# A two-layer recurrent block on one core: stages joined without meetings, the next batch's norm placed in the output projection, int4 tiles scaled before their stage

## The chip, the cores and the metric

The kernel runs on one core of a Trainium2 chip. The core has five engines that work side by side and meet only over semaphores: TensorE (PE, matrix products into PSUM), VectorE (DVE), ScalarE (ACT), GpSimd (POOL) and SyncE (SP, which here only issues loads). The metric is the device time of one execution in microseconds (us).

## The reference

Two layers, each `x = x + s * silu(f)` with a layer norm in front; batch 2, 512 tokens, width 512.

```python
x = hidden                                   # (2, 512, 512)
xn = layernorm(x)
s = mamba2(xn, in_proj, conv, ...)           # 128 heads of 64, state 128, chunks of 128 tokens
g = silu(ffn(xn, ternary gate/up/down * scale per row))      # 512 -> 1792 -> 512
x = x + s * g
xn = layernorm(x)
s = attention(xn, w_qkv, two causal convolutions on q and k, l2 norm, rope, softmax, w_o)
g = silu(ffn(xn, int4 gate/up/down * scale per group of 128 inputs))
x = x + s * g
```

Everything is float32.

## The kernel before

The two batch rows are computed one after the other (`for b in range(NB)`), each as a chain of stages, and all weights stream from HBM in tiles of 128x512. In every stage the five engines run their own hand-written programs.

**Weight tiles.** SP loads a tile into `raw` (`load_tile`, six slots; a slot is free when the tile six before it has been split). ACT rounds it to `w_hi` (`make_hi`, three slots, free when PE has used the tile three before), POOL forms `w_lo`, the rest (`make_lo`), and PE multiplies three times: `w_hi` by the low part of the input, `w_lo` by the high part, `w_hi` by the high part (`split3`, lines 334 to 336). Ternary tiles need no `w_lo`. Int4 tiles of the second FFN have a step ahead: DVE multiplies the integers by a broadcast row of scales, `q_scale`, into `w_f` (`scale_tile`), and ACT and POOL split `w_f`.

**Stages of one batch.** Norm 0 (`ln0_*`), the Mamba projections of B, C and dt (`bc_*`, 16 tiles and a chain of small steps for the decays), the scan (`scan_*`), the first FFN (`ffn_*`, kind 0), norm 1 (`ln1_*`), attention (`att_*`: qkv, convolutions, 32 units of softmax, the output projection of 8 tiles called O here), the second FFN (kind 1), and the store.

**Meetings.** `meet` drains an engine, adds one to a semaphore, and waits until PE, DVE, ACT and POOL have all done so. There are four in each batch: within norm 0, after the scan, within norm 1, and after attention; SP waits for the last of them too before it loads `q_scale`. They let buffers of different stages lie at the same addresses: the FFN's buffers, `xt` (the norm's own copy of the input), `sq`, `w_f` and `q_scale` share space with those of scan and attention.

**The border of the batches.** Behind the second FFN of batch 0, PE forms the mean of the next rows from `xt` (line 507), DVE subtracts it, ACT squares, PE forms the variance (line 476), ACT takes the root, DVE the reciprocal and the product, ACT and DVE the high and low parts `xh` and `xl`, and only then can the first `bc` tile start. ACT issues the store of batch 0 and the loads of the `bc` parameters in between.

**The decays.** Within `bc` ACT stores the decays to HBM, and SP waits for that (`decay_stored`) after it has issued 18 tiles, then loads the decays back, broadcast, and goes on with tile 18.

Of the kernel before, what the change touches and what calls it, by code (L numbers as in the profile page):

```python
# [81 lines left out]
def place_memory(nc, ctx, A):  # L82
# [30 lines left out]
    with ExitStack() as scope:  # L113
# [18 lines left out]
        with ExitStack() as inner:  # L132
            m.dtx = sb("dtx", [P, 11, T], scope=inner)
            m.adt_tok = sb("adt_tok", [P, NC - 1, H], scope=inner)
            m.ea = sb("ea", [P, 1], scope=inner)
# [13 lines left out]
    with ExitStack() as scope:  # L149
# [57 lines left out]
def place_semaphores(nc, ctx):  # L207
# [295 lines left out]
def ln0_pe(pe, m, s, b):  # L503
    pe.wait_ge(s.x_loaded, (b + 1) * 16)
    pe.wait_ge(s.ff_hh, b * 2 * MF + 1)
    for k in range(KX):
        mm = pe.matmul(m.ps[:, LN_MEAN, :], m.mean_w[:, :], m.xt[:, k, :], start=k == 0, stop=k == KX - 1)
    mm.then_inc(s.ln_mm, 1)
    for k in range(KX):
        variance(pe, m, s, b, 0, k)  # L510
    meet(pe, s, b, IN_LN0)


def ln0_act(act, m, s, b):
# [2 lines left out]
    act.wait_ge(s.stored, b * KX * 16 + 1)
    deviation(act, m, s, b, 0)
    meet(act, s, b, IN_LN0)
    bc_prepare(act, m, s)  # L520
    for k in range(KX):
        high_part(act, m, s, b, 0, k)


def ln0_dve(dve, m, s, b):
    dve.wait_ge(s.x_loaded, (b + 1) * 16)
# [8 lines left out]
def ln1_pe(pe, m, s, b):
# [16 lines left out]
def ln1_dve(dve, m, s, b):  # L552
# [153 lines left out]
def bc_act(act, m, s, b):  # L706
# [560 lines left out]
def scan_loads(sp, m, s, b):  # L1267
# [17 lines left out]
    def weights(o, n):  # L1285
        load_tile(sp, m, s, o.at, n, m.A["wf"][n])

    def step(o):
# [5 lines left out]
        if o.first and i == 0:  # L1294
            weights(o, 18)
            weights(o, 19)
        elif o.last and i >= 7:
# [85 lines left out]

def ffn_act(act, m, s, b, kind):
    if kind == 0:
        act.dma_start(m.fs[:, :], m.A["fs"]).then_inc(s.fs_loaded, 16)
# [36 lines left out]
    if kind == 1:  # L1423
        for k in range(KX):
            act.wait_ge(s.fo_x, b * 2 * KX + KX + (k + 1))
            act.dma_start(m.A["out"][bass.ds(b, 1), :, k, :].rearrange("o p t -> p (o t)"),
                          m.xo[:, k, :]).then_inc(s.stored, 16)


def scale_tile(dve, m, s, at, n):  # L1430
# [9 lines left out]
def ffn_dve(dve, m, s, b, kind):  # L1440
    start = Stage(dve, b, kind)
    if kind == 0:
        dve.wait_ge(s.fs_loaded, (b + 1) * 16)
    else:
        for k in range(RING):
            scale_tile(dve, m, s, start.at, start.base + k)
# [795 lines left out]
```

## Time and profile before

| | us |
|---|---|
| median of 3 runs | 2892.9 (2890.89 to 2895.38) |
| profiled execution, its own time | 2893.07 |
| its span, first to last instruction | 2891.3 |
| PE busy | 2705.3 |
| DVE busy | 1977.0 |
| ACT busy | 1465.6 |
| POOL busy | 1412.5 |

Read the busy times as shares of the span first: one engine is close to it and the others are not. Then go to the waits of that engine, which list by instruction what it stood still for, and then to the timeline at the borders of stages. A row of the timeline gives the start, the duration of the group, engine, line, operation, output and inputs, the count, and in brackets the idle time ahead of it and what ended that. `DVEq`, `ACTq`, `SPq` are the engines' instruction queues (waits, drains, issues of DMA).

### The profile page before, as it was taken

How to read it: one execution, taken by the hardware profiler on the slowest of the kernel's cores; microseconds unless marked ns; L12 is line 12 of the kernel's file. 1: busy time of each engine (PE TensorE's matmuls, PEld its weight loads, DVE VectorE, ACT ScalarE, POOL GpSimd, SP SyncE). 2: the span in 40 equal slices, each digit the busy share in tenths (PEclk: the TensorE clock that was granted, in tenths of full speed). 3: DMA queues.
4: the chain of work that ended last, by engine and by line, in shares of the span. 5: the costliest groups of instructions: out<-in, count | busy, mean ns of one | idle time of the engine just before them, and what ended most of it. 6: DMA issues, size and time to landing. Idle time of an engine off the chain costs nothing.

```text
span 2891.3 us, 42591 instructions
## 1 busy us (share of the span) xinstructions
PE 2705.3 (94%) x15406; PEld 2154.7 (75%) x15406; DVE 1977.0 (68%) x3046; ACT 1465.6 (51%) x2996; POOL 1412.5 (49%) x1020
## 2 busy tenths in 40 slices
PE   6899999999989899988978999999999898999888
PEld 4688888888878577657856888888888685776577
DVE  5799999999972441363467999999999624414534
ACT  5455556555545332373365555555555453324633
POOL 2366666666640233354423766666666403343543
PEclk9899999999999899999989999999999898999999
DMA  3344444444425223205523444444444252221064
GB/s 99 109 160 143 146 152 154 146 155 150 143 95 143 76 80 82 61 1 171 167 66 127 150 157 144 143 150 159 143 152 156 87 142 72 80 81 52 12 189 131
DMA packets 163504, 348.96 MB, mean 121 GB/s; under 512 B 19809, under 2 KB 21601, under 8 KB 162657
## 3 DMA queue, kind: packets, MB, share of 16 engines
q1 hardware_dynamic: 156096, 334.57, 36.5%
q10 hardware_dynamic: 7200, 11.68, 1.2%
q8 instruction: 125, 2.05, 0.3%
q14 instruction: 83, 0.67, 0.1%
HBM read 343.15 MB, written 3.01 MB: 120 GB/s over the span
## 4 chain that ended last, share of the span: by engine, by line
PE 77%; DVE 13%; ACT 4%; issue 2%; POOL 2%; DMA 1%; ACTq 0%; DVEq 0%; SPq 0%; POOLq 0%
PE ps L334 14%; PE ps L336 14%; PE ps L335 14%; PE ps L948 4%; PE ps L970 4%; PE ps L971 4%; PE ps L972 4%; PE ps L1347 3%; PE ps L936 3%; PE ps L1348 3%; PE ps L953 3%; PE ps L924 2%; DVE ps L1138 2%; DVE s_tok L1192 1%; POOL Pm L1960 1%
## 5 line engine op out<-in xcount | busy, mean ns | idle before, releaser
L413 POOL TENSOR_TENSOR w_lo<-raw,w_hi 128x512 fp32r<-128x512 f32 x576 | 843.2, 1472 | 750.9 <-ACT w_hi L406 750.6
L406 ACT ACTIVATE w_hi<-raw 128x512 fp32r<-128x512 f32 (+1 forms) x660 | 413.4, 628 | 556.8 <-PE ps L336 280.4
L334 PE MATMUL ps<-xl,w_hi 128*128 128x512 f32 x1472 | 602.9, 410 | 40.5 <-POOL w_lo L413 25.6
L335 PE MATMUL ps<-xh,w_lo 128*128 128x512 f32 x1472 | 582.5, 396 | 0.0
L336 PE MATMUL ps<-xh,w_hi 128*128 128x512 f32 x1472 | 582.5, 396 | 0.0
L1138 DVE TENSOR_TENSOR_SCAN ps<-eL,ident 128x512 f32<-128x512 f32 x256 | 460.7, 1800 | 0.5
L1051 ACT ACTIVATE Xd<-Xk,to_end 128x64 f32<-128x64 f32 x768 | 222.2, 338 | 355.2 <-DVE Xk L1130 355.2
L334 PEld LDWEIGHTS ps<-xl,w_hi 128*128 128x128 f32 x1472 | 282.5, 192 | 106.7 <-issue 36.7
L1250 POOL TENSOR_TENSOR yacc<-yacc,ysq 128x512 f32<-128x512 f32 x112 | 144.6, 1291 | 435.6 <-ACT ysq L1069 435.6
L336 PEld LDWEIGHTS ps<-xh,w_hi 128*128 128x128 f32 x1472 | 281.3, 191 | 60.8
L335 PEld LDWEIGHTS ps<-xh,w_lo 128*128 128x128 f32 x1472 | 282.8, 192 | 57.4 <-issue 3.4
L1162 DVE SCALAR_TENSOR_TENSOR hs<-ps,jp,hs 128x509 f32<-128x509 f32 (+2 forms) x384 | 286.0, 745 | 38.9 <-ACT hs L1029 29.3
L1241 POOL TENSOR_TENSOR Ce<-CT,eC 128x768 f32<-128x768 f32 x128 | 235.9, 1843 | 0.0
L970 PE MATMUL ps<-w_hi,yl 128*128 128x512 f32 x512 | 218.1, 426 | 6.4 <-DVE yl L1152 6.4
L971 PE MATMUL ps<-w_lo,yh 128*128 128x512 f32 x512 | 204.6, 400 | 0.0
L972 PE MATMUL ps<-w_hi,yh 128*128 128x512 f32 x512 | 203.9, 398 | 0.0
L948 PE MATMUL ps<-Mm,Xk 128*64 128x128 f32 x2048 | 184.8, 279 | 9.3 <-DVE Ss L1175 9.3
L413 POOL TENSOR_TENSOR w_lo<-w_f,w_hi 128x512 fp32r<-128x512 f32 x84 | 112.8, 1344 | 140.9 <-ACT w_hi L406 140.9
L1146 DVE TENSOR_TENSOR Mm<-ps,GT 128x512 f32<-128x512 f32 x256 | 175.7, 686 | 4.4
L948 PEld LDWEIGHTS ps<-Mm,Xk 128*64 128x64 f32 x2048 | 119.6, 137 | 56.3 <-issue 56.3
L334 PE MATMUL ps<-q1l,w_hi 128*128 128x512 f32 x384 | 159.2, 415 | 0.0
L336 PE MATMUL ps<-q1h,w_hi 128*128 128x512 f32 x384 | 152.0, 396 | 0.0
(233 smaller groups left out, 4920.3 us busy)
## 6 DMA issues: line engine op xcount, KB each, us to landing
raw<-in_wf SPq DMA_DIRECT2D x576, 256.0 KB, 4.2
eL<-step_decay SPq DMA_DIRECT2D x128, 512.0 KB, 4.2
eC<-chunk_decay SPq DMA_DIRECT2D x128, 384.0 KB, 4.7
raw<-in_wi SPq DMA_DIRECT2D x168, 256.0 KB, 2.7
q_scale<-in_q_scales SPq DMA_DIRECT2D x84, 256.0 KB, 3.5
xt<-in_x ACTq DMA_DIRECT2D x3, 1024.0 KB, 7.9
fx<-in_x ACTq DMA_DIRECT2D x2, 1024.0 KB, 5.3
out_x<-xo ACTq DMA_DIRECT2D x8, 256.0 KB, 2.5
```

Source lines behind the costliest of these rows:

```text
L334: pe.matmul(out, hi, xlo, start=first, stop=False)
L335: pe.matmul(out, lo, xhi, start=False, stop=False)
L336: return pe.matmul(out, hi, xhi, start=False, stop=last)
L406: act.activation(m.w_hi[:, n % RING, :], src, ACT.Copy).then_inc(s.hi_ready, 1)
L413: pool.tensor_tensor(m.w_lo[:, n % RING, :], src, m.w_hi[:, n % RING, :].bitcast(F32), ALU.subtract).then_inc(s.lo_ready, 1)
L948: mm = pe.matmul(out, m.Xk[:, c, r, :], m.Mm[:, k % 2, r, c * P:(c + 1) * P], start=True, stop=c == 0)
L970: pe.matmul(out, m.yl[:, k % 2, cols], hi, start=t == 0, stop=False)
L971: pe.matmul(out, m.yh[:, k % 2, cols], lo, start=False, stop=False)
L972: mm = pe.matmul(out, m.yh[:, k % 2, cols], hi, start=False, stop=t == NT - 1)
L1138: dve.tensor_tensor_scan(m.ps[:, LB, :], m.eL[:, k % 2, r * T:(r + 1) * T], m.ident4[:, :], 0.0, ALU.mult, ALU.add).then_inc(s.scanned, 1)
L1162: dve.scalar_tensor_tensor(m.hs[:, k % 2, 3 - tap:T], m.ps[:, HB, 0:T - (3 - tap)], tile_param(m, o, tap, k), m.hs[:, k % 2, 3 - tap:T], A ...
L1241: pool.tensor_tensor(m.Ce[:, k % 2, :, :], m.CT[:, k % NT, P:T].unsqueeze(1).to_broadcast([P, 2, LATER]), m.eC[:, k % 4, :, :], ALU.mult). ...
```

## The change

All four meetings go. For this, buffers get places of their own: `w_f`, `q_scale` and `sq` move beside the buffers of attention, the FFN's small buffers behind a gap under `oh` and `ol`, `BT`, `jp` and `bcp` to a part of the scan's area, and `xt` is dropped: the input is loaded into `xn` and normed in place. Where a meeting protected a buffer, single waits stand now. Three things move:

- The norm of batch 1 moves into attention of batch 0. Its load and those of the `bc` parameters are issued by ACT at unit 16 of 32; the mean stands ahead of O on PE, the squares after O's first output, the variance ahead of its third, the root after it, and the reciprocal and product on DVE behind the first three int4 tiles. `xh` and `xl` of batch 1 are made at the end of the second FFN. The store of batch 0 goes into the first steps of `bc`.
- `q_scale` is loaded from the end of the q and k norms on, ahead of the int4 tiles on SP, and the first three int4 tiles are scaled, and split, during O.
- SP loads tiles 18 to 21 ahead of its wait for the decays. `fs`, the scales of the first FFN, is loaded once.

```diff
-N_MEET = 4
-(IN_LN0, AFTER_SCAN, IN_LN1, AFTER_ATT) = range(N_MEET)
+UNDER_O = 10700
...
-def meet(eng, s, b, k):
-    eng.drain().then_inc(s.met, 1)
-    eng.wait_ge(s.met, (b * N_MEET + k + 1) * 4)
-    eng.sem_inc(s.meeting_left, 1)
-LN_MEAN, LN_VAR = 0, 1
+LN_MEAN, LN_VAR = 2, 3
...
+def normalise0(dve, m, s, b):
+    inverse_deviation(dve, m, s, b, 0)
+    dve.wait_ge(s.ln_rs, b * 2 + 1)
+    for k in range(KX):
+        dve.wait_ge(s.ln_sq, b * 2 * KX + (k + 1))
+        dve.tensor_tensor(m.xn[:, k, :], m.xn[:, k, :], m.rstd[:, :], ALU.mult).then_inc(s.ln_xn, 1)
...
-FIRST = N_BC + 2
+FIRST = N_BC + RAW
...
-def bc_prepare(act, m, s):
+def bc_prepare(act, m, s, b):
+    act.dma_start(m.xn[:, :, :], m.A["x"][b]).then_inc(s.x_loaded, 16)
...
     for i in range(N_BC + 1):
+        if b and 1 <= i <= KX:
+            store(act, m, s, b - 1, i - 1)
+        if i == G:
+            act.wait_ge(s.stored, b * KX * 16 + 1)
...
 def ffn_pe(pe, m, s, b, kind):
         if f >= 2:
             pe.wait_ge(s.ff_h, o.h + (f - 1))
+        elif kind == 1:
+            pe.wait_ge(s.s2_copied, b * KX + (f + 3))
+            if f == 1 and b + 1 < NB:
+                pe.wait_ge(s.ln_sd, (b + 1) * 2 + 1)
...
 def ffn_act(act, m, s, b, kind):
-        act.dma_start(m.fs[:, :], m.A["fs"]).then_inc(s.fs_loaded, 16)
-        load_x(act, m, b, s.fx_loaded, m.fx)
+        act.wait_ge(s.m_ready, (b + 1) * TILES * 2 + 1)
+        act.dma_start(m.fx[:, :, :], m.A["x"][b]).then_inc(s.fx_loaded, 16)
...
     o = run_stages(act, b, kind, stage)
+    if kind == 1 and b + 1 < NB:
+        act.wait_ge(s.w_used, o.at.tiles + (o.base + N_FFN - 2 + RING))
+        nxt = At(act, b + 1)
+        for k in range(KX):
+            high_part(act, m, s, b + 1, 0, k)
+            if k < 2:
+                make_hi(act, m, s, nxt, k)
...
 def scale_tile(dve, m, s, at, n):
-    dve.wait_ge(s.lo_ready, at.los + (lo_number(n - RING) + RAW + 1))
+    if k >= RING:
+        dve.wait_ge(s.lo_ready, at.los + (lo_number(n - RING) + RAW + 1))
...
 def ffn_dve(dve, m, s, b, kind):
     run_stages(dve, b, kind, stage)
+    if kind == 1 and b + 1 < NB:
+        for k in range(KX):
+            low_part(dve, m, s, b + 1, 0, k)
...
 def att_pe(pe, m, s, b):
+    if b + 1 < NB:
+        pe.wait_ge(s.p_ready, first + N_UNITS)
+        mean0(pe, m, s, b + 1)
     pe.wait_ge(s.o_lo, (b + 1) * MQ + 1)
     for mt in range(KX):
+        if mt == 2 and b + 1 < NB:
+            variance0(pe, m, s, b + 1)
...
 def att_act(act, m, s, b):
     for now, middle, late in in_units((0, 3, 5)):
+        if now == N_UNITS // 2 and b + 1 < NB:
+            act.wait_ge(s.ln_xl, (b + 1) * 3 * KX)
+            act.wait_ge(s.q_final, row + NF + 1)
+            bc_prepare(act, m, s, b + 1)
...
         for half in range(2):
-            if 2 * mt + half + RING < N_WO:
+            if 2 * mt + half + RING < N_WO + RING:
                 make_hi(act, m, s, at, A_WO + 2 * mt + half + RING)
         act.wait_ge(s.w_used, at.tiles + (A_WO + 2 * mt + 2 + RING))
         act.activation(m.s2[:, mt, :], m.ps[:, mt % 2, :], ACT.Copy).then_inc(s.s2_copied, 1)
+        if mt == 0 and b + 1 < NB:
+            squares0(act, m, s, b + 1)
+        if mt == 2 and b + 1 < NB:
+            deviation(act, m, s, b + 1, 0)
...
 def att_dve(dve, m, s, b):
+    if b + 1 < NB:
+        centre0(dve, m, s, b + 1)
+    for k in range(RING):
+        scale_tile(dve, m, s, at, BASE_FFN1 + k)
+    if b + 1 < NB:
+        normalise0(dve, m, s, b + 1)
...
 def ffn_loads(sp, m, s, b, at, kind):
-    for k in range(RAW):
-        load_tile(sp, m, s, at, base + k, m.A["wi0" if kind == 0 else "wi1"][k])
     if kind == 1:
-        sp.wait_ge(s.met, (b * N_MEET + AFTER_ATT + 1) * 4)
+        sp.wait_ge(s.q_final, (b + 1) * NF + 1)
         for k in range(RAW):
             sp.dma_start(m.q_scale[:, k, :], m.A["q_scales"][k:k + 1, :].to_broadcast([P, 512])
                          ).then_inc(s.q_loaded[k], 16)
+    for k in range(RAW):
+        load_tile(sp, m, s, at, base + k, m.A["wi0" if kind == 0 else "wi1"][k])
```

On DVE at the end of batch 0's attention, before (`ol` is the low part of the last attention output, `w_f` a scaled int4 tile, `hf` and `hl` the FFN's hidden rows):

```order
L1907 TENSOR_TENSOR nmax<-row_max,rq 128x2
L1912 RECIPROCAL rs<-p_sum 128x2 x2
L1922 TENSOR_TENSOR ol<-ps,oh 128x512 x2
L1436 TENSOR_TENSOR w_f<-raw,q_scale 128x512 x5
L1458 SCALAR_TENSOR_TENSOR hf<-ps,gs 128x512
L1461 TENSOR_TENSOR hl<-hf,hh 128x512
L1436 TENSOR_TENSOR w_f<-raw,q_scale 128x512 x3
```

And after, the same place:

```order
L1923 TENSOR_TENSOR ol<-ps,oh 128x512 x2
L440 TENSOR_TENSOR xn<-xn,ps 128x512 x4
L1427 TENSOR_TENSOR w_f<-raw,q_scale 128x512 x3
L457 RECIPROCAL rstd<-std 128x512
L518 TENSOR_TENSOR xn<-xn,rstd 128x512 x4
L1427 TENSOR_TENSOR w_f<-raw,q_scale 128x512 x2
L1443 SCALAR_TENSOR_TENSOR hf<-ps,gs 128x512
L1446 TENSOR_TENSOR hl<-hf,hh 128x512
```

The centring stands ahead of the first three scaled tiles, and reciprocal and product between the third and the fourth.

On ACT at the border of the batches, before (`gg` is the FFN's output, `sq` and `std` the norm's, `BT` the first `bc` tile):

```order
L1414 ACTIVATE hh<-hf 128x512
L1421 ACTIVATE gg<-ps 128x512 x4
L1426 DMA out_x<-xo 128x512 x4
L406 ACTIVATE w_hi<-raw 128x512 x3
L460 ACTIVATE sq<-xn 128x512 x4
L449 ACT_TABLE_LOAD
L449 ACTIVATE unused<-eps 128x1
L466 ACTIVATE std<-ps,eps 128x512
...
L485 ACTIVATE xh<-xn 128x512 x4
L713 ACT_TABLE_LOAD
L713 ACTIVATE ea<-alog 128x1
L406 ACTIVATE w_hi<-raw 128x512
```

And after:

```order
L1394 ACTIVATE hh<-hf 128x512
L471 ACTIVATE xh<-xn 128x512
L392 ACTIVATE w_hi<-raw 128x512
L471 ACTIVATE xh<-xn 128x512
L392 ACTIVATE w_hi<-raw 128x512
L471 ACTIVATE xh<-xn 128x512 x2
L1408 ACTIVATE gg<-ps 128x512 x4
L392 ACTIVATE w_hi<-raw 128x512
L700 ACT_TABLE_LOAD
L700 ACTIVATE ea<-alog 128x1
L392 ACTIVATE w_hi<-raw 128x512
L579 ACTIVATE BT<-ps,bcp 128x512
```

The high parts and two split tiles of the next batch stand ahead of `gg`; root, squares and the parameter loads have left this place, and the four stores follow one by one behind `BT`.

## Rows read from the trace of the kernel before

**Rows 1.** The page's busy times.

```profile
PE 2705.3 (94%) x15406; PEld 2154.7 (75%) x15406; DVE 1977.0 (68%) x3046; ACT 1465.6 (51%) x2996; POOL 1412.5 (49%) x1020
```

**Rows 2.** Waits of PE: us in total, times, longest.

```profile
PE ps L334 <- POOL w_lo L413: 25.6, 6, 8.9
...
PE ps L476 <- DVEq L342: 13.4, 2, 6.7
PE ps L334 <- DVE xl L490: 13.0, 2, 6.5
...
PE ps L1347 <- DVEq L342: 1.8, 2, 0.9
```

**Rows 3.** Timeline of PE, batch 0 (start, us, then what): last unit, O, second FFN.

```profile
1294.41 0.98 PE L1691 MATMUL ps<-PT,vtok 128*64 128x128 f32 x12
1296.81 0.50 PE L334 MATMUL ps<-ol,w_hi 128*128 128x512 f32 x1 [1.42 <-DVE ol L1922]
...
1328.42 0.77 PE L334 MATMUL ps<-xl,w_hi 128*128 128x512 f32 x1 [8.94 <-POOL w_lo L413]
...
1342.33 0.40 PE L334 MATMUL ps<-hl,w_hi 128*128 128x512 f32 x1
```

**Rows 4.** Timeline of PE, the same border in batch 1.

```profile
2765.20 0.76 PE L334 MATMUL ps<-xl,w_hi 128*128 128x512 f32 x1 [8.85 <-POOL w_lo L413]
...
2777.60 0.40 PE L334 MATMUL ps<-hl,w_hi 128*128 128x512 f32 x1
```

**Rows 5.** Timelines of SP, DVE and POOL at that border of batch 0.

```profile
1320.17 3.76 SPq L2003 DMA_DIRECT2D q_scale<-in_q_scales  x6
...
1325.52 0.69 DVE L1436 TENSOR_TENSOR w_f<-raw,q_scale 128x512 f32<-128x512 int32 x1 [28.76 <-DMA q_scale<-in_q_scales]
...
1327.01 1.26 POOL L413 TENSOR_TENSOR w_lo<-w_f,w_hi 128x512 fp32r<-128x512 f32 x1 [13.89 <-ACT w_hi L406]
```

**Rows 6.** Timeline of PE between the batches: mean, first tile of `bc`.

```profile
1446.87 3.60 PE L507 MATMUL ps<-xt,mean_w 128*128 128x512 f32 x8
...
1468.54 0.77 PE L334 MATMUL ps<-xl,w_hi 128*128 128x512 f32 x1 [6.52 <-DVE xl L490]
```

**Rows 7.** Timeline of ACT there: FFN output, a parameter load, split after `bc` tile 1.

```profile
1447.07 2.06 ACT L1421 ACTIVATE gg<-ps 128x512 f32<-128x512 f32 x4 [4.17 <-PE ps L336]
...
1463.31 0.46 ACTq L632 DMA_DIRECT2D dtb<-in_dtb  x1
...
1480.57 0.63 ACT L406 ACTIVATE w_hi<-raw 128x512 fp32r<-128x512 f32 x1 [5.24 <-PE ps L336]
```

**Rows 8.** Timeline of DVE there: first convolution of `bc`.

```profile
1475.36 2.31 DVE L606 SCALAR_TENSOR_TENSOR BT<-ps,bcp,BT 128x509 f32<-128x509 f32 x3 [3.78 <-ACT BT L596]
```

**Rows 9.** Timelines of ACT and PE in norm 1, batch 0: first square, first variance matmul.

```profile
961.56 0.63 ACT L460 ACTIVATE sq<-xn 128x512 f32<-128x512 f32 x1 [8.20 <-DVE xn L454]
...
967.48 2.04 PE L476 MATMUL ps<-sq,mean_w 128*128 128x512 f32 x2 [6.68 <-DVEq L342]
```

**Rows 10.** Timelines of PE and ACT: end of `bc` tile 15, split of tile 18.

```profile
105.32 0.39 PE L336 MATMUL ps<-xh,w_hi 128*128 128x512 f32 x1
...
106.65 0.63 ACT L406 ACTIVATE w_hi<-raw 128x512 fp32r<-128x512 f32 x1 [6.89 <-DMA raw<-in_wf]
```

**Rows 11.** Timelines of DVE and POOL at the first FFN's end, batch 0.

```profile
952.23 0.69 DVE L1474 TENSOR_TENSOR sT<-gt,fx 128x512 f32<-128x512 f32 x1
952.84 1.76 DVE L1472 TENSOR_TENSOR gt<-gg,sT 128x512 f32<-128x512 f32 x1
...
952.40 4.99 POOL L413 TENSOR_TENSOR w_lo<-raw,w_hi 128x512 fp32r<-128x512 f32 x3 [95.34 <-ACT w_hi L406]
```

**Rows 12.** Timeline of ACT in the units of batch 0: last exponential, next copy.

```profile
1249.24 0.47 ACT L1792 ACTIVATE Pm<-ps,nmax,rq 128x128 f32<-128x128 f32 x1
...
1250.36 0.81 ACT L1802 ACTIVATE PT<-ps 128x768 f32<-128x768 f32 x1 [0.56 <-PE ps L1677]
```

**Rows 13.** The page's DMA issues: count, KB each, median us to landing.

```profile
raw<-in_wf SPq DMA_DIRECT2D x576, 256.0 KB, 4.2
```

More of the change, by code:

```diff
@@ L134, in place_memory @@
             m.adt_tok = sb("adt_tok", [P, NC - 1, H], scope=inner)
+            m.BT = sb("BT", [P, G, T], scope=inner)
+            m.jp = sb("jp", [P, PJ, TILES], scope=inner)
+            m.bcp = sb("bcp", [P, 2 * G, 5], scope=inner)
             m.ea = sb("ea", [P, 1], scope=inner)
@@ L186, in place_memory @@
             m.rs = sb("rs", [P, 4, 2], scope=inner)
+            m.w_f = sb("w_f", [P, RING, 512], scope=inner)
+            m.q_scale = sb("q_scale", [P, RAW, 512], scope=inner)
+            m.sq = sb("sq", [P, KX, T], scope=inner)
     with ExitStack() as scope:
+        m.gg = sb("gg", [P, KX, T], scope=scope)
+        m.gt = sb("gt", [P, KX, T], scope=scope)
+        m.xo = sb("xo", [P, KX, T], scope=scope)
         m.fx = sb("fx", [P, KX, T], scope=scope)
-        m.fs = sb("fs", [P, 2 * MF + KX], scope=scope)
+        m.staged = sb("staged", [P, 2, P], scope=scope)
+        sb("under_oh_ol", [P, UNDER_O], scope=scope)
         m.gs = sb("gs", [P, 2, T], scope=scope)
@@ L500, in normalise, with mean0, variance0, squares0 @@
             low_part(dve, m, s, b, part, k - 1)
-def ln0_pe(pe, m, s, b):
+def mean0(pe, m, s, b):
     pe.wait_ge(s.x_loaded, (b + 1) * 16)
-    pe.wait_ge(s.ff_hh, b * 2 * MF + 1)
     for k in range(KX):
-        mm = pe.matmul(m.ps[:, LN_MEAN, :], m.mean_w[:, :], m.xt[:, k, :], start=k == 0, stop=k == KX - 1)
+        mm = pe.matmul(m.ps[:, LN_MEAN, :], m.mean_w[:, :], m.xn[:, k, :], start=k == 0, stop=k == KX - 1)
     mm.then_inc(s.ln_mm, 1)
+def variance0(pe, m, s, b):
     for k in range(KX):
         variance(pe, m, s, b, 0, k)
-    meet(pe, s, b, IN_LN0)
-def ln0_act(act, m, s, b):
+def squares0(act, m, s, b):
     for k in range(KX):
         square(act, m, s, b, 0, k)
[L517 to L526, printed above, removed]
+def centre0(dve, m, s, b):
     dve.wait_ge(s.ln_mm, b * 4 + 1)
     for k in range(KX):
-        centre(dve, m, s, b, 0, m.xt, k)
-    meet(dve, s, b, IN_LN0)
+        centre(dve, m, s, b, 0, m.xn, k)
+def normalise0(dve, m, s, b):
     inverse_deviation(dve, m, s, b, 0)
-    normalise(dve, m, s, b, 0)
+    dve.wait_ge(s.ln_rs, b * 2 + 1)
+    for k in range(KX):
+        dve.wait_ge(s.ln_sq, b * 2 * KX + (k + 1))
+        dve.tensor_tensor(m.xn[:, k, :], m.xn[:, k, :], m.rstd[:, :], ALU.mult).then_inc(s.ln_xn, 1)
 def ln1_pe(pe, m, s, b):
@@ L539, in ln1_pe @@
     mm.then_inc(s.ln_mm, 1)
-    meet(pe, s, b, IN_LN1)
 def ln1_act(act, m, s, b):
@@ L637, in b_transposes @@
     pe.wait_ge(s.conv_ready, convs + (g + 1))
+    if g == 0 and b:
+        pe.wait_ge(s.fo_g, b * 2 * KX)
     if g >= 2:
@@ L1285, in weights @@
     def weights(o, n):
-        load_tile(sp, m, s, o.at, n, m.A["wf"][n])
+        if n >= FIRST:
+            load_tile(sp, m, s, o.at, n, m.A["wf"][n])
     def step(o):
@@ L1293, in step @@
                 chunk_decay(o, 0)
[L1294 to L1297, printed above, removed]
+        if o.last and i >= 7:
             if i < 9:
                 weights(o, o.w0 + (31 + i))
-        else:
+        elif not o.first or i:
             for n in range(3):
@@ L1422, in ffn_act, with store @@
                        scale=m.fs[:, 2 * MF + k:2 * MF + k + 1] if kind == 0 else 1.0).then_inc(s.fo_g, 1)
[L1423 to L1427, printed above, removed]
+    if kind == 1 and b + 1 < NB:
+        make_hi(act, m, s, nxt, RING - 1)
+def store(act, m, s, b, k):
+    act.wait_ge(s.fo_x, b * 2 * KX + KX + (k + 1))
+    act.dma_start(m.A["out"][b, :, k, :], m.xo[:, k, :]).then_inc(s.stored, 16)
 def scale_tile(dve, m, s, at, n):
@@ L1440, in ffn_dve @@
 def ffn_dve(dve, m, s, b, kind):
[L1441 to L1446, printed above, removed]
     def stage(o, f, col):
@@ L1464, in ffn_dve @@
     run_stages(dve, b, kind, stage)
+    if kind == 1 and b + 1 < NB:
+        for k in range(KX):
+            low_part(dve, m, s, b + 1, 0, k)
     u = number(dve, (b * 2 + kind) * KX)
@@ L2051, in _ @@
                 act.dma_start(dst, A[name]).then_inc(s.const_loaded, 16)
-            load_x(act, m, 0, s.x_loaded, m.xt)
+            act.dma_start(m.fs[:, :], A["fs"]).then_inc(s.fs_loaded, 16)
+            bc_prepare(act, m, s, 0)
             act.wait_ge(s.const_loaded, 16 * N_CONSTANTS)
             act.activation(m.sel[:, :, :], m.staged[:, :, :], ACT.Copy).then_inc(s.sel_ready, 1)
+            first_hi(act, m, s, 0, 0)
+            squares0(act, m, s, 0)
+            deviation(act, m, s, 0, 0)
+            for k in range(KX):
+                high_part(act, m, s, 0, 0, k)
+            act.wait_ge(s.fs_loaded, 16)
             for b in range(NB):
-                first_hi(act, m, s, b, 0)
-                ln0_act(act, m, s, b)
                 bc_act(act, m, s, b)
                 scan_act(act, m, s, b)
-                meet(act, s, b, AFTER_SCAN)
                 ffn_act(act, m, s, b, 0)
@@ L2064, in _ @@
                 att_act(act, m, s, b)
-                meet(act, s, b, AFTER_ATT)
                 ffn_act(act, m, s, b, 1)
-            act.wait_ge(s.x_loaded, (NB + 1) * 16)
+            for k in range(KX):
+                store(act, m, s, NB - 1, k)
         @block.vector
@@ L2071, in _ @@
             dve.wait_ge(s.const_loaded, 16 * N_CONSTANTS)
+            dve.wait_ge(s.fs_loaded, 16)
+            centre0(dve, m, s, 0)
+            inverse_deviation(dve, m, s, 0, 0)
+            normalise(dve, m, s, 0, 0)
             for b in range(NB):
-                ln0_dve(dve, m, s, b)
                 bc_dve(dve, m, s, b)
                 scan_dve(dve, m, s, b)
-                meet(dve, s, b, AFTER_SCAN)
                 ffn_dve(dve, m, s, b, 0)
```

36 lines of the change are left out of this document (3 added, 33 removed).

## The prediction

> **What bounds the kernel now.** First the busy times: PE holds 94% of the span, no other engine over 68% [rows 1]. So only what PE stands still for, or does slowly afterwards, can be won. Then the list of PE's waits, which shows where [rows 2]: for POOL's `w_lo` at the start of the second FFN, for DVE's queue inside norm 1 (a meeting, twice 6.7 us), for `xl` at the start of a batch, and 0.9 us twice for the meeting behind the scan. Last the timeline at these borders, engine by engine, because the wait that the list names is the last link of a chain, and the change cuts chains. Inside the stages PE is hardly ever idle and I expect no change there. The profiled execution took 2893.07 us, 1.8 us more than its span and 0.2 over the median; I subtract from it and call the difference to the median nothing. About 0.2% (6 us) is what a measurement of this kernel can tell from no change.
>
> **The change part by part.**
>
> *Prices.* One tile of 12 matmuls at full clock: O's eight tiles take from 1296.81 to 1328.42 - 8.94 = 1319.48, 22.67 us, so 2.83 each [rows 3]. The mean, four f32 products in eight passes, is 3.60 us [rows 6]; the variance has the same shape and gets the same price. One DMA issue holds ACT's queue for 0.46 us, some 0.48 with the step to the next [rows 7].
>
> *Second FFN, both batches.* Now everything at its start hangs behind the last meeting: SP issues `q_scale` at 1320.17, DVE scales at 1325.52, POOL splits at 1327.01, PE starts at 1328.42 after 8.94 us and then runs its first matmuls at half speed [rows 3, 5]. After the change `q_scale` lands during the units, since SP waits only for the k and q norms; `raw` tiles behind it on SP need POOL's `w_lo` of O's third and later tiles first, as before, and lie ready some 10 us before use. ACT makes `w_hi` of the first int4 tile once O's sixth tile is used, two tiles or 5.7 us before O ends, and POOL needs 1.3 us for `w_lo` [rows 5]. So PE goes from O into the FFN without a gap and at full clock. In batch 1: O ends at 2765.20 - 8.85 = 2756.35, four tiles later is 2767.7, the fifth tile now starts at 2777.60 [rows 4]: **9.9 us won**. In batch 0, PE first forms the next batch's mean behind the units (they end at 1294.41 + 0.98 = 1295.39) and the variance within O: O ends at 1295.39 + 3.60 + 22.67 + 3.60 = 1325.26. Part of the mean lies under the 1.42 us that PE waits there for `ol` anyway [rows 3]. Four tiles later is 1336.6, against 1342.33: **5.7 won**, the norm's 7.2 us of matmuls already paid. DVE's new queue there holds reciprocal and product between the third and fourth scaled tile, and they wait for the root on ACT, which waits for the variance; the fourth tile is scaled some 7 us later than it could be, but PE has three split tiles, 8.5 us, in hand. Of the waits added on PE, the one on the copies of O is over when ACT copies, and the root is long done.
>
> *The loads at unit 16, batch 0.* ACT issues six DMAs, 2.9 us of its queue, ahead of a copy and exponentials on which scores, maxima and transposes hang in turn. The queue can start on them while the exponentials already handed over still run: the last begins at 1249.24, the next copy follows at 1250.36 [rows 12]. So 2.9 - 1.1 = 1.8 stays at most in my reading, less what the 0.56 us of idle at the copy absorbs: **1.2 lost**; bounds 0 and 2.9. Their landing has 16 units of time.
>
> *The border of the batches.* PE ends the FFN at 1446.87, starts the next `bc` at 1468.54, at half speed, and ACT can split behind `bc` tile 1 at 1480.57 [rows 6, 7]; from there ACT's chain of small steps sets the pace. After: mean, variance, root and product are done, ACT makes `xh` and two `w_hi` in the 4.17 us in which it waits for the FFN's last tiles [rows 7], and PE runs tile 0, the dt product (eight f32 passes as the mean, 3.60) and tile 1 from 1446.87 on: 2.83 + 3.60 + 2.83 ends at 1456.1. That is 24.4 us earlier. The four stores, now in ACT's steps 1 to 4, cost between 0 and 1.9 us of queue; the first lies in a wait and the others largely beside running activations: 0.5. **23.9 won**; bounds 17.6 (below) and 24.4. The wait for the stores at step 8 is over long before.
>
> *What covers it.* DVE must form four `xl` and eight products and sums ahead of its first `bc` convolution, now at 1475.36 [rows 8], while POOL splits three tiles. Beside POOL's splitting a product of two SBUF inputs took 1.76 us in place of 0.69 [rows 11]. I take it that each split costs DVE one such 1.07 us: the mixes finish near 1455, still in front of what ACT needs. The Trainium skill (SBUF — State Buffer, "Who interferes with whom") has a rule that speaks against this placement: a DVE instruction with two SBUF inputs and a GpSimd instruction that reads SBUF exclude each other, and the second waits for the first to finish. The trace agrees in 1.76 against 0.69.
>
> *Norm 1, both batches.* The meeting holds PE from its first square until 967.48; the square is written at 961.56 + 0.63 [rows 9], so with 0.1 for the semaphore the variance can start at 962.3. `xl` comes every 1.3 us, faster than PE's step there, so the chain behind (root, reciprocal, the scaling of qkv) moves by 5.2 us each time: **10.4 won**.
>
> *Behind the scan.* PE's two waits of 0.9 [rows 2] go, all their tiles being split: **1.8 won**.
>
> *Tile 18, both batches.* ACT waits for its load until 106.65; PE has used tile 15 at 105.32 + 0.23 [rows 10]. With 18 to 21 loaded ahead of the wait for the decays, that is 1.1 twice: **2.2 won**. The 6.89 us of idle that the row names is not all to be had, because PE would be late next.
>
> *Start.* x is issued one DMA later, 0.5 us, and PE waits for it; the parameter loads come behind it: **0.5 lost**, bounds 0 and 1.5. The new places of buffers cost nothing by themselves: no operation changes shape or engine. Removed drains cost what the waits above show.
>
> *Sum.* 9.9 + 5.7 - 1.2 + 23.9 + 10.4 + 1.8 + 2.2 - 0.5 = 52.2; 2893.07 - 52.2 = **2841 us**.
>
> **The rivals.**
>
> *DVE sets the border.* If the convolution chain, and not ACT's, carries `bc`, then its first convolution counts: after the first `gg` at 1447.07 + 0.6 DVE has two `xl` left (1.4), eight mixes (5.5) and three blocks of 1.07: 1457.8, which is 17.6 us before 1475.36 in place of 23.9. With the full price of stores and loads (1.4 and 1.7 more) that gives 2841 + 6.3 + 3.1 = 2850. For it: DVE does more there than now and is hit by POOL. Against it: DVE idles 3.78 us before that convolution [rows 8] and so has room. By the rule of the Trainium skill named above (SBUF — State Buffer, "Who interferes with whom") a block lasts at most one POOL instruction, which would not change this sum.
>
> *The second FFN still waits.* Should its first tiles come late in both batches (DVE held in its row ahead of them, or `raw` behind O's tiles), the 15.6 us stay: 2857. Against it stands the count of 5.7 us above.
>
> *DMA issues hold ACT until they land.* Slower than before: five more issues ahead of the norm at the start, six at unit 16, four in `bc`; at 4.2 us each [rows 13] that is 63 us, 2904. It decides from 52 / 15 = 3.5 us an issue. Against it: issues now follow one another in half a microsecond [rows 7].
>
> **How the numbers follow.** The forecast of 2841 has 0.78, with its own range 2835 to 2847; DVE at the border 0.13; the FFN still waiting 0.06; the ACT queue 0.03. The range reaches below for a shorter tile than 2.83 and loads that cost nothing (2834), above for the first rival (2850) and part of a mix with the second: 2833 to 2853. Faster by over 0.2%: the first three cases, 0.97; slower: the last, 0.02 of its 0.03; same 0.01.
>
> **What would show it.** After: no wait of PE for DVE's queue; the mean ahead of O and the variance between O's fourth and fifth tile; no gap of PE between O and the FFN, and full clock there; PE's gap between the batches under 1 us; norm 1's wait down from 6.7 to some 1.5 us. A gap of over 1 us at unit 16 to 18 more than before is the ACT queue. It is wrong if PE waits inside the FFN or `bc` for something new, or if the time lies outside 2833 to 2853.

## The result, and the profile after

The changed kernel takes 2822.4 us in the median (2820.4 to 2823.1), the kernel before 2893.1 beside it: a ratio of 0.975, with an interval of 0.974 to 0.977. The forecast was 2841, with a range of 2833 to 2853. So the direction was right, and 70 us were won where 52 were expected; the time lies 11 us below the range.

The profiled execution took 2823.06 us, its span 2820.9. Busy times first, from the page of the changed kernel (they answer to [rows 1]):

```profile
PE 2685.7 (95%) x15406; PEld 2140.9 (76%) x15406; DVE 1980.8 (70%) x3046; ACT 1464.2 (52%) x2996; POOL 1413.8 (50%) x1020
```

PE has the same number of instructions and 19.6 us less busy time than in [rows 1]. So not only waiting went: matmuls ran faster, at a mean granted clock of 0.982 in place of 0.970. Next the waits of PE in the changed kernel (us in total, times, longest):

```profile
PE ps L492 <- DMA xn<-in_x: 12.7, 1, 12.7
PE ps L524 <- DVE sT L1462: 10.6, 8, 2.3
...
PE ps L330 <- POOL w_lo L399: 7.9, 4, 2.7
...
PE ps L330 <- DVE xl L476: 6.4, 1, 6.4
...
PE ps L462 <- ACT sq L446: 4.6, 3, 1.5
...
PE ps L628 <- ACT Btok L646: 1.2, 1, 1.2
```

Against [rows 2]: DVE's queue is gone as a cause, `w_lo` fell from 25.6 to 7.9 with a longest wait of 2.7, and `xl` waits once, at the start, in place of twice.

**Where the time came from.** Both kernels run the same matmuls in the same order, apart from the moved mean and variance. So the start of a matmul in the trace of before, less its start in the trace of after, is what has been won up to there. Read at the borders of the stages, that gives:

| stretch | forecast, us | won, us | won so far, batch 0, then all |
|---|---|---|---|
| start and `bc` of batch 0 | -0.5 | -0.6 | -0.6 |
| tile 18, batch 0 and batch 1 | 2.2 | 9.1 + 8.1 | |
| scan | 0 | -1.5 - 1.4 | 7.0 (batch 0) |
| behind the scan | 1.8 | 1.4 + 5.7 | 8.4 |
| norm 1 | 10.4 | 4.9 + 5.6 | 13.3 |
| attention up to O | -1.2 | -1.1 - 1.5 | 12.2 |
| second FFN, batch 0, the norm's matmuls paid | 5.7 | 6.7 | 18.9 |
| border of the batches | 23.9 | 24.4 | 43.4 |
| second FFN, batch 1 | 9.9 | 10.5 | 70.3 |

The large moves came as forecast. One term is out by a factor of eight, tile 18, and one by four, behind the scan. These two are the surplus.

**Second FFN and border.** PE's timeline of the changed kernel at the places of [rows 3, 6] (start, duration, then what; the idle time ahead would stand in brackets):

```profile
1283.12 3.70 PE L492 MATMUL ps<-xn,mean_w 128*128 128x512 f32 x8
...
1297.85 3.60 PE L462 MATMUL ps<-sq,mean_w 128*128 128x512 f32 x8
...
1312.24 0.40 PE L332 MATMUL ps<-oh,w_hi 128*128 128x512 f32 x1
1312.47 0.39 PE L330 MATMUL ps<-xl,w_hi 128*128 128x512 f32 x1
...
1427.70 0.39 PE L332 MATMUL ps<-hh,w_hi 128*128 128x512 f32 x1
1427.93 0.40 PE L330 MATMUL ps<-xl,w_hi 128*128 128x512 f32 x1
```

O passes into the second FFN at 1312.47 and the FFN into the next `bc` at 1427.93 with no bracket at all, at 0.39 to 0.40 us a matmul, where [rows 3, 6] have 8.94 and 6.52 us of idle and then 0.77.

**Norm 1**, answering to [rows 9], ACT and then PE of the changed kernel:

```profile
953.08 0.63 ACT L446 ACTIVATE sq<-xn 128x512 f32<-128x512 f32 x1 [8.19 <-DVE xn L440]
...
953.86 2.05 PE L462 MATMUL ps<-sq,mean_w 128*128 128x512 f32 x2 [1.53 <-ACT sq L446]
```

The variance starts 0.78 us after the start of the first square, where it was 5.92: 5.1 us, as the working said.

**Unit 16.** ACT of the changed kernel; `ACTq` rows are its issues of loads:

```profile
1235.68 1.02 ACT L1795 ACTIVATE PT<-ps 128x1024 f32<-128x1024 f32 x1
1235.71 0.34 ACTq L614 DMA_DIRECT2D xn<-in_x  x1
...
1236.59 0.46 ACT L1785 ACTIVATE Pm<-ps,nmax,rq 128x128 f32<-128x128 f32 x1
...
1238.27 0.45 ACTq L617 DMA_DIRECT2D jp<-in_jp  x1
1238.83 0.81 ACT L1795 ACTIVATE PT<-ps 128x768 f32<-128x768 f32 x1 [1.25 <-PE ps L1665]
```

Three microseconds of issues ran beside a copy and exponentials that ACT already had, and the next copy waited for PE, not for them. What this stretch lost was lost elsewhere: what has been won in batch 0 falls from 13.9 to 12.2 between 1215 and 1227 us of before, ahead of unit 16 (1250 there), and batch 1, which has no such loads, loses as much.

### The profile page after: what moved, and what is told of

It reads as the page before. It is cut to its first block, busy times and chain, and to the rows that moved or that the text cites. A ratio compares the mean times of both kernels' runs of the same rounds, so it can differ in the third digit from the quotient of the medians.

```text
span 2820.9 us, 42527 instructions
## 1 busy us (share of the span) xinstructions
PE 2685.7 (95%) x15406; PEld 2140.9 (76%) x15406; DVE 1980.8 (70%) x3046; ACT 1464.2 (52%) x2996; POOL 1413.8 (50%) x1020
## 3 DMA queue, kind: packets, MB, share of 16 engines
q8 instruction: 125, 2.05, 0.3%
## 4 chain that ended last, share of the span: by engine, by line
PE 79%; DVE 13%; ACT 4%; issue 2%; POOL 1%; DMA 0%; ACTq 0%; DVEq 0%
PE ps L330 15%; PE ps L332 14%; PE ps L331 14%; PE ps L939 4%; PE ps L961 4%; PE ps L963 4%; PE ps L962 4%; PE ps L927 3%; PE ps L1336 3%; PE ps L1337 3%; PE ps L944 3%; PE ps L915 2%; DVE ps L1129 2%; DVE s_tok L1183 2%; DVE hs L1153 1%
## 5 line engine op out<-in xcount | busy, mean ns | idle before, releaser
L331 PE MATMUL ps<-q1h,w_lo 128*128 128x512 f32 x384 | 151.5, 395 | 0.0
```

Source lines behind the costliest of these rows:

```text
L331: pe.matmul(out, lo, xhi, start=False, stop=False)
```

## The experiments

Each line "measured" gives the median, and the ratio to the kernel before on the same chip with its interval. The changed kernel beside e11 and e12 was 2822.3 (0.976, 0.974 to 0.977). "By aligned starts" means the comparison of matmul starts described above, between the profiled executions of two kernels; these profiled executions are single ones, and need not lie at the median.

### Tile 18 put back: e1

```diff
-FIRST = N_BC + RAW
+FIRST = N_BC + 2
...
+        if o.first and i == 0:
+            weights(o, 18)
+            weights(o, 19)
```

> The changed kernel with one part undone: SP again loads tiles 18 and 19 only behind its wait for the decays. Theory A (the load held ACT for about 5 us in each batch, since ACT's split waited for tile 15 alone, which PE had ended at 101.34 us, and not for the tile that ends at 105.32; behind the split stood the copies that PE's transposes need, and PE then ran at half speed): slower than the changed kernel by 14 to 17 us, so 2836 to 2840 us, with a PE gap of about 3.4 us at the transposes near 109 us. Theory B (the prediction's term of 1.1 us a batch is right, and the surplus of 18.6 us over the forecast comes from somewhere else, the meetings or the clock): slower by 2 us, 2824 to 2825.

Measured: 2843.4 (2838.7 to 2844.7), 0.982 (0.981 to 0.984), so some 21 us slower than the changed kernel, more than the 14 to 17 of theory A. Theory B is out. The profiled execution, the fastest of the four, is 15.7 us slower than that of the changed kernel. In it the steps at tile 18, by aligned starts, are 9.1 and 9.3 us, and the other differences, 4.8 us won behind the first scan and 3.2 lost behind the second among them, go with the clock (below); the slower three executions have no trace. PE of e1, then the same place in the changed kernel (`L628` forms token copies of B, `L638` the products with C):

```profile
108.40 1.06 PE L628 MATMUL ps<-ident,BT 128*128 128x128 f32 x4 [3.41 <-ACT Btok L646]
110.34 2.05 PE L638 MATMUL ps<-CT,BT 128*128 128x128 f32 x8 [0.89 <-ACT CT L748]
```

```profile
106.16 0.60 PE L628 MATMUL ps<-ident,BT 128*128 128x128 f32 x4
106.59 1.06 PE L638 MATMUL ps<-CT,BT 128*128 128x128 f32 x8
```

With the late tile PE stands still twice, 4.3 us, and then needs 2.05 for what took 1.06. A window of 25 us there, e1 and then the changed kernel, has the clock that TensorE was granted as a share of full speed: 0.86 against 1.00 (us; busy time of PE, its weight loads, DVE, ACT, POOL; then this clock, called PEclk, the DMA share and GB/s).

```profile
100.00:125.00 25.00, 20.71 (x102) 16.94 (x101) 14.98 (x21) 9.95 (x21) 5.84 (x5) 0.86 0.55 179
```

```profile
100.00:125.00 25.00, 22.73 (x149) 19.20 (x148) 22.06 (x35) 12.03 (x25) 10.92 (x8) 1.00 0.59 184
```

### Tile 18 alone, in the kernel before: e2

```diff
-FIRST = N_BC + 2
+FIRST = N_BC + RAW
...
```

> The kernel before with one part alone: tiles 18 to 21 loaded ahead of SP's wait for the decays; all meetings stay. Theory A: faster than before by 14 to 17 us, 2876 to 2879. Theory B: faster by 2 us, 2891. If A holds in the changed kernel only (a clock that the meetings spoil again), between the two.

Measured: 2877.8 (2872.7 to 2880.3), 0.994 (0.993 to 0.996): 16.4 us faster with every meeting in place. The steps at tile 18, by aligned starts, are 9.1 and 8.1, as in the changed kernel. Theory A holds, and needs nothing else of the change.

### Tile 18 ahead, 19 to 21 not: e3

```diff
-FIRST = N_BC + RAW
+FIRST = N_BC + 3
...
+        if o.first and i == 0:
+            weights(o, 19)
```

> The changed kernel with tile 18 alone ahead of the wait for the decays; 19 to 21 come behind it. Theory A says that the split of tile 18 is what ACT was held at. If tile 19's own load is late too, a smaller stop moves to the next split. Theory A with nothing behind it: 2822, as the changed kernel (within 1 us). Theory A with the stop moved on by one tile: slower by 4 to 10 us. Theory B: 2822 to 2823.

Measured: 2821.2 (2817.9 to 2823.7), 0.975 (0.974 to 0.976). No stop moves on to the next tile; one tile is the whole of it.

### The order on ACT alone, in the kernel before: e12

The loads stay late; ACT splits tile 18 behind the last convolutions.

```diff
-            make_hi(act, m, s, at, i + RING)
+            if i < N_BC - 1:
+                make_hi(act, m, s, at, i + RING)
...
+    make_hi(act, m, s, at, N_BC - 1 + RING)
```

> The kernel before with one move on ACT: the split of tile 18 stands behind the convolutions, silus and token copies of bc's last two steps instead of ahead of them; SP's loads stay as they were, tile 18 behind the decays. If what cost the time was the work that stood behind the split on ACT (theory A), nearly all of the gain of the earlier load comes this way too: faster than before by 13 to 16 us, 2877 to 2880, with no PE gap at the transposes near 109 us. If the late tile itself is what PE lacked, the gap moves from the transposes to tile 18: faster by less than 4 us.

Measured: 2880.0 (2879.8 to 2881.5), 0.996 (0.994 to 0.998): 12.9 us faster, at the lower edge of theory A, far from the rival. The steps at tile 18 are 6.8 and 7.6. ACT and PE of e12:

```profile
104.14 0.58 ACT L659 ACTIVATE Btok<-ps 128x512 f32<-128x512 f32 x1
105.65 0.63 ACT L406 ACTIVATE w_hi<-raw 128x512 fp32r<-128x512 f32 x1 [0.94 <-DMA raw<-in_wf]
...
104.46 0.60 PE L641 MATMUL ps<-ident,BT 128*128 128x128 f32 x4
104.90 1.06 PE L651 MATMUL ps<-CT,BT 128*128 128x128 f32 x8
```

The tile lands as late as ever, ACT now waits 0.94 us for it in place of 6.89 [rows 10], and PE has no gap. So PE did not lack tile 18. It lacked the copies that stood behind tile 18's split on ACT.

### The meeting behind the scan put back: e4

```diff
                 scan_pe(pe, m, s, b)
+                meet(pe, s, b, 0)
```

(and so on ACT, DVE and POOL)

> The changed kernel with the meeting behind the scan put back on PE, DVE, ACT and POOL. The prediction's price is one PE wait of 0.9 us in each batch: slower by 1.8 us. Theory C (the two traces, aligned, show 1.4 us won in batch 0 and 5.6 in batch 1 from the scan's end into the first FFN, of which only 0.9 is the wait and the rest matmuls at half speed behind it): slower by 5 to 8 us. Rival: the 5.6 us of batch 1 are no effect of the meeting but of where the clock happened to stand: slower by 1 to 3 us, with half-speed matmuls at either place in the profile or in neither.

Measured: 2830.4 (2825.4 to 2831.0), 0.978 (0.977 to 0.980). By the median that is theory C; by its profile it is not. PE of e4 behind the scan, batch 0 and batch 1:

```profile
857.58 1.97 PE L1019 MATMUL ps<-ident,s_tok 128*128 128x128 f32 x16 [2.92 <-DVE s_tok L1192]
860.46 0.47 PE L1345 MATMUL ps<-xl,w_hi 128*128 128x512 f32 x1 [0.91 <-DVEq L339]
...
2249.85 3.68 PE L1019 MATMUL ps<-ident,s_tok 128*128 128x128 f32 x16 [2.92 <-DVE s_tok L1192]
2254.43 0.76 PE L1345 MATMUL ps<-xl,w_hi 128*128 128x512 f32 x1 [0.90 <-DVEq L339]
```

The same idle times twice, 2.92 and 0.9; in batch 0 the transposes then take 1.97 us, in batch 1 3.68. The windows around it show the granted clock (columns as in e1), first e4, then the changed kernel, then e10 of below, which has no meeting:

```profile
830.00:870.00 40.00, 29.24 (x171) 23.77 (x170) 17.75 (x31) 16.56 (x32) 7.79 (x6) 0.91 0.25 81
2225.00:2265.00 40.00, 29.08 (x123) 23.11 (x122) 12.51 (x22) 14.06 (x27) 2.87 (x3) 0.70 0.23 73
```

```profile
830.00:870.00 40.00, 30.04 (x153) 24.11 (x153) 15.62 (x27) 14.22 (x27) 6.79 (x5) 0.74 0.24 73
2225.00:2265.00 40.00, 30.17 (x176) 24.61 (x175) 17.25 (x29) 16.66 (x32) 7.06 (x5) 0.91 0.28 89
```

```profile
830.00:870.00 40.00, 30.18 (x176) 24.73 (x175) 18.09 (x31) 17.21 (x32) 7.92 (x6) 0.91 0.26 86
2215.00:2255.00 40.00, 30.17 (x155) 24.21 (x154) 15.48 (x26) 14.14 (x27) 6.65 (x5) 0.74 0.23 73
```

In these six windows the granted clock is either 0.91 or 0.70 to 0.74, with the meeting and without it. Against the changed kernel, the aligned starts of e10 jump here by 4.8 us forward in batch 0 and by 4.7 back in batch 1. The changed kernel happened to stand at 0.74 in batch 0 and at 0.91 in batch 1; the kernel before at 0.74 and 0.79. So the 5.7 us of batch 1 are 0.9 of meeting and about 4.8 of clock. The profiled execution of e4 was 2.3 us slower than that of the changed kernel, as the rival said; its other three, at a mean granted clock of 0.977 against 0.980, took 4 to 6 us more, which fits one more border at the lower clock. What decides on which side a border falls is open.

All thirteen traces say the same. The same 140 matmuls, from the scan's last products (`Ce` by `Ss`) into the first FFN, counted out in each batch, took 35.4 to 35.7 us (6 times), 38.8 (once) or 40.3 to 40.7 (11 times) where there is no meeting, and 36.9 (once) or 41.1 to 42.9 (7 times) where there is one. So the meeting costs some 1 us, and the other 4.8 come and go without it. In batch 1 the changed kernel stood on the fast side in each of its two traces, and so did e3 and e6; e5, e7, e10 and e11, which have no meeting there either, stood on the slow side. Whether the meeting changes the odds cannot be told from 8 cases.

### The meeting of norm 1 put back: e5

```diff
     mm.then_inc(s.ln_mm, 1)
+    meet(pe, s, b, 0)
```

(at the place of before, and so on ACT, DVE and POOL)

> The changed kernel with the meeting within norm 1 put back on PE, DVE, ACT and POOL. The prediction's price is 5.2 us a batch: slower by 10.4 us, 2832 to 2834, and PE's longest wait at the variance back at 6.7 us. Rival: POOL or ACT is late there anyway, so that the meeting costs less than 3 us a batch: slower by under 6 us. Second rival: PE stands still longer and then runs more matmuls at half speed, as at tile 18: slower by 14 us or more.

Measured: 2830.2 (2826.9 to 2832.0), 0.978 (0.977 to 0.980): 8 us. PE's wait is back in full:

```profile
PE ps L471 <- DVEq L339: 13.4, 2, 6.7
```

The aligned starts lose 4.3 and 5.4 at norm 1, 9.7 in all against 10.4, for 5.1 us more of idle each time. So the price holds, without the slower matmuls that tile 18 had behind it; 1.6 a batch then come back in the units, 4.7 go with the clock behind the second scan, and some 4 were won at the start and in the two `bc`, so that the profiled execution is only 6.4 slower.

### The loads of unit 16 on SP: e6

```diff
-            act.wait_ge(s.ln_xl, (b + 1) * 3 * KX)
             act.wait_ge(s.q_final, row + NF + 1)
-            bc_prepare(act, m, s, b + 1)
...
+            sp.wait_ge(s.ln_xl, (b + 1) * 3 * KX)
+            bc_prepare(sp, m, s, b + 1)
```

> The changed kernel with the loads of x and of the five parameters of batch 1 issued by SP, behind the six scale rows, in place of ACT at unit 16. The prediction counted 1.2 us (0 to 2.9) for ACT's six issues: faster by 1.2 us. Against it, the trace of the changed kernel shows no loss at unit 16, the issues running beside a copy and exponentials already handed over: the same time, within 1 us, and the starts of PE's transposes of units 16 to 18 unchanged against units 12 to 14.

Measured: 2822.4 (2818.0 to 2823.8), 0.975 (0.974 to 0.977). The same time. By aligned starts e6 wins 0.3 us at 1242 and has lost them again by 1248; from 1195 to 1427 the difference is 0.0. The issues held PE's next transposes by 0.3 us and cost nothing in the end.

### The meeting behind attention put back, early scaling kept: e7

```diff
                 att_pe(pe, m, s, b)
+                meet(pe, s, b, 0)
```

(and so on ACT, DVE and POOL)

> The changed kernel with the meeting behind attention put back on PE, DVE, ACT and POOL, while the scale rows stay early and the first three int4 tiles stay scaled early. It parts the 15.6 us that the prediction gave the second FFN (22 by the aligned traces, the norm's matmuls not counted). Theory D (most of it is the early scaling; the meeting alone costs PE the copy of O's last output, 0.6, two semaphores, and POOL's first low part, 1.3, so 2.5 us a batch): slower by 5 us, up to 8 with matmuls at half speed behind it. Theory E (most of it is the meeting itself): slower by 14 to 22 us.

Measured: 2840.6 (2839.5 to 2841.8), 0.982 (0.981 to 0.983): 18 us, which would be theory E. But of the 16.4 of the profiled execution 5.1 are the clock behind the second scan; the 11 that are left lie between the theories. At the FFN the aligned starts lose 7.2 in batch 0 and 4.6 in batch 1. PE, DVE and POOL of e7 in batch 0, and PE in batch 1:

```profile
1316.29 0.77 PE L333 MATMUL ps<-xl,w_hi 128*128 128x512 f32 x1 [5.20 <-POOL w_lo L408]
...
1312.16 2.50 DVE L527 TENSOR_TENSOR xn<-xn,rstd 128x512 f32<-128x512 f32 x4
...
1314.88 4.18 POOL L408 TENSOR_TENSOR w_lo<-w_f,w_hi 128x512 fp32r<-128x512 f32 x3 [10.15 <-DVEq L339]
...
2711.36 0.47 PE L333 MATMUL ps<-xl,w_hi 128*128 128x512 f32 x1 [2.77 <-POOL w_lo L408]
```

In batch 1 the wait is 2.77, close to the 2.5 of theory D, and slower matmuls follow it. In batch 0 the meeting also waits for DVE's product of the moved norm, which ends at 1314.66, and POOL splits behind it. So 11.8 of the 22 us at the two FFN starts, about half, hang on the meeting's absence, and beside a meeting batch 0, which has the early norm, loses 2.6 more than batch 1, which has none.

### Two versions to beat both: e10 and e11

e10 loads x of batch 0 first, on SP, and lets PE release the four outputs of an FFN's last tile one by one; e11 adds the order of the start.

```diff
+            if f == MF - 1 and k < KX - 1:
+                mm.then_inc(s.ff_dn, 1)
...
+            act.wait_ge(s.ff_dn, (b * 2 + kind) * (KX - 1) + (k + 1))
...
+    sp.dma_start(m.xn[:, :, :], m.A["x"][0]).then_inc(s.x_loaded, 16)
```

> A version to beat both, with two additions to the changed kernel. First, the x of batch 0 is loaded by SP ahead of the weight tiles, in place of ACT as the ninth of its loads: PE's first wait of 12.7 us for x should end 4 to 5 us earlier. Second, the last down tile of each FFN releases its four outputs one by one, so that ACT's first gg starts after 3 of 12 matmuls, 9 x 0.23 = 2.1 us earlier: at norm 1 of both batches and at the end, 3 x 2.1 = 6.2 us at most, less if DVE's eight products and sums were late anyway (then still 2.1, since they start earlier). Expected: faster than the changed kernel by 8 to 11 us, 2811 to 2814. Rival: the start is held by the constants and by ACT's first activation, not by x (then 2 us there), and norm 1 is held by PE's own mean (then nothing there): 2818 to 2820.

Measured: 2819.7 (2813.1 to 2821.8), 0.975 (0.973 to 0.977): the rival's time, not the expected one. PE's first row in e10 shows why:

```profile
13.10 5.37 PE L493 MATMUL ps<-xn,mean_w 128*128 128x512 f32 x8 [13.10 <-ACT sel L2065]
```

The wait only changed its name, from x to ACT's `sel`, which needs the last of the constants. The releases won 2.8 us at norm 1 of batch 0, 1.3 in batch 1, and 2.0 at the end, so that the rival was right on the start and wrong on norm 1. e11 gives PE what it needs first:

```diff
+            act.dma_start(m.mean_w[:, :], A["mean_w"]).then_inc(s.mean_loaded, 16)
...
+            squares0(act, m, s, 0)
+            act.wait_ge(s.const_loaded, 16 * (N_CONSTANTS - 1))
+            deviation(act, m, s, 0, 0)
             act.activation(m.sel[:, :, :], m.staged[:, :, :], ACT.Copy).then_inc(s.sel_ready, 1)
```

> The version e10 (x of batch 0 loaded first by SP, the four outputs of each last down tile released one by one) with the rest of the start put right: e10 won nothing at the start, since its x had landed 6.5 us into the span, but PE waited until 13.10 for the other constants and for ACT's first activation, sel. Here the averaging matrix is loaded first with a semaphore of its own, PE and DVE wait for the other constants behind the first norm, and ACT makes the squares and the root before sel and the first three high parts. Expected: PE's first matmul at 6.6 to 8 instead of 13.1, the first bc tile 5 to 6.5 us earlier than in e10, so 2813 to 2815 against e10's 2819.7. Rival: ACT's table load, the root and the splits now stand in each other's way, so that the first bc tile is less than 2 us earlier: 2818 to 2820.

Measured: 2814.5 (2806.6 to 2814.7), 0.972 (0.971 to 0.974), 7.8 us below the changed kernel on the same chip.

```profile
6.12 6.20 PE L494 MATMUL ps<-xn,mean_w 128*128 128x512 f32 x8 [6.12 <-DMA mean_w<-in_mean_w]
...
24.88 0.77 PE L332 MATMUL ps<-xl,w_hi 128*128 128x512 f32 x1 [7.42 <-DVE xl L478]
```

PE starts 6.6 us earlier and the first tile of `bc` 5.6 earlier than in the changed kernel, and that is kept through the scan (6.3 at its end). By the second `bc` 9.3 are won; 5.1 of them go with the clock behind the second scan, where the changed kernel stood on the fast side.

> The changed kernel itself on the chip of these two, to compare with: 2820 to 2824.

Measured: 2822.3 (2819.3 to 2823.4), 0.976 (0.974 to 0.977).

## Why the prediction was right and where it was wrong

**Tile 18 is the step that failed.** The working said that ACT waits for the load until 106.65 and that "PE has used tile 15 at 105.32 + 0.23 [rows 10]", so that 1.1 us were to be had. That row, headed there as the end of `bc` tile 15, is the end of tile 16, the scan's first: count in groups of 12 matmuls from the first tile of `bc`. Tile 15 ended with the first row here (PE of before, and last ACT's token copy):

```profile
101.11 0.40 PE L336 MATMUL ps<-xh,w_hi 128*128 128x512 f32 x1
101.34 0.60 PE L641 MATMUL ps<-ident,BT 128*128 128x128 f32 x4
...
109.09 0.99 PE L641 MATMUL ps<-ident,BT 128*128 128x128 f32 x4 [3.38 <-ACT Btok L659]
...
108.36 0.58 ACT L659 ACTIVATE Btok<-ps 128x512 f32<-128x512 f32 x1
```

The split of tile 18 waits for tile 15 and its load alone, so it could start at 101.6, and the load cost ACT 5 us, not 1.1. The working then dismissed the 6.89 us of idle "because PE would be late next". The last two rows show the opposite: PE stood waiting for ACT's token copy, which is queued behind the split and ran at 108.36, after the split of 106.65 [rows 10]. What the step left out is the question that it asked elsewhere, who is queued behind the waiting instruction. e1, e2 and e12 give 6.8 to 9.3 us a batch, 4.3 of them PE's idle in batch 0 and the rest slower matmuls; the term should have been some 16 (e2), not 2.2.

**Behind the scan** the mechanism, 0.9 a batch, was right, and e4 shows that wait again; 4.8 us more came with the clock at that border, which no term held. The change cannot be shown to have caused them: for the prediction they were luck. Taken with tile 18 this is 20 us, against a surplus of 18; the scans and attention take back most of what is over.

**The second FFN, the border and norm 1** were forecast at 49.9 and gave 52.1. The counts of tiles from a border to the fifth tile, and from the FFN's end to ACT's split behind `bc` tile 1, carried. PE pays 3.4 us for the variance and 1.9 for the mean, whose other half lies under its wait for `ol`, as the working had it.

**The loads of unit 16** cost 0, the lower bound, not 1.2 (e6). The 2.6 us lost in attention go with the clock: the windows around the first units of both batches (columns as above) have PEclk at 0.91 and 0.89 in the kernel before, and at 0.74 and 0.83 in the changed one.

```profile
1205.00:1225.00 20.00, 14.51 (x90) 8.33 (x89) 13.19 (x31) 12.82 (x29) 6.71 (x7) 0.91 0.10 27
2645.00:2675.00 30.00, 24.43 (x176) 14.86 (x176) 21.25 (x52) 20.32 (x51) 10.89 (x12) 0.89 0.04 10
```

```profile
1191.00:1211.00 20.00, 14.84 (x72) 8.29 (x72) 11.52 (x27) 11.74 (x27) 6.71 (x7) 0.74 0.31 105
2583.00:2613.00 30.00, 24.42 (x171) 14.69 (x172) 20.68 (x53) 20.21 (x51) 10.89 (x12) 0.83 0.20 63
```

The 2.9 us lost in the scans are not explained. They go evenly, 0.2 us in some 75. e2, which has the early tile in the layout of before, does not lose them, and e1, which has the late tile in the new layout, does, so the new layout is suspected; it was not tried by itself.

**The rivals.** DVE did not set the border: its mixes (products and sums) ended 8.8 us behind the FFN, against 8.1 in the working, and ACT's split behind `bc` tile 1 waited 3.68 us for PE. Beside POOL's splits two of its eight steps took 1.64 and 1.78 in place of 0.69, as in [rows 11]; the Trainium skill (SBUF — State Buffer, "Who interferes with whom") says that such pairs exclude each other, and these rows of ACT, DVE and POOL agree: DVE's step ends 0.54 us behind POOL's.

```profile
1437.09 0.64 ACT L392 ACTIVATE w_hi<-raw 128x512 fp32r<-128x512 f32 x1 [3.68 <-PE ps L332]
...
1434.22 1.78 DVE L1460 TENSOR_TENSOR gt<-gg,s 128x512 f32<-128x512 f32 x1
...
1434.14 1.32 POOL L399 TENSOR_TENSOR w_lo<-raw,w_hi 128x512 fp32r<-128x512 f32 x1
```

The second FFN did not wait. Issues did not hold ACT until they landed.

**The range** was too narrow above all on its lower side: 2833 took the smaller price of each unknown, and the misread row was not among the unknowns.

## What to carry to other kernels

When an in-order engine waits for a transfer, price what stands behind the waiting instruction, and who waits for that; e12 shows that moving the waiting instruction a few places back won 12.9 us where loading earlier won 16.4 (e2). Name the tile that a row belongs to by counting from a row that is known, before a term rests on it. And look for a wait's whole list of conditions: at the start, x loaded first won nothing until the constants and `sel` were out of the way.

## What the runs showed of the hardware

- A short stop of PE can cost twice. At tile 18 4.3 us of idle were followed by matmuls of 0.63 us in place of 0.39, with a mean granted clock of 0.86 over 25 us (e1) in place of 1.00, and the step came to 8 or 9 us (e1, e2); around norm 1 5.1 us more of idle cost 4.3 and 5.4 (e5).
- The same stop need not cost the same. Behind the scan, with idle times of 2.92 and 0.9 in both batches, e4 ran on at a mean granted clock of 0.91 once and of 0.70 once, 6.0 us apart over the same 140 matmuls; without a meeting the two sides lie 4.8 apart. Single executions of one kernel differ by as much, and their clock with them: e11 took 2806.6 at a mean granted clock of 0.985 and 2814.3 to 2814.7 at 0.981.
- Six issues of loads by ACT, 3.0 us of its queue, ran beside its own copy and exponentials, held PE by 0.3 us for a moment and cost nothing in the end (e6).
